# Issuing each group's first phase-B step one iteration earlier, ahead of the previous group's second projection

## The chip, the cores and the metric

The program runs on all 8 cores of one Trainium2 chip. Each core works alone on its own 2048 rows; the cores exchange nothing. The metric is device time in microseconds of the slowest core, the median of the runs.

## What is computed

One transformer layer on x of shape (2, 8192, 1024), 16 heads of 64, float32. The reference, cut to what matters:

```python
q = x @ Wq.T + bq ; k = x @ Wk.T + bk ; v = x @ Wv.T + bv   # rope on q and k over the head axis
ctx = softmax(q k^T within 256 positions each way) @ v
a   = ctx @ Wo.T + bo
x1  = layernorm(x + a)
xd  = fp6_quantise_dequantise(x1, blocks of 32)   # wd likewise from the weight
f   = xd @ wd.T + bias
out = layernorm(x1 + f)
```

## The kernel before

A core makes 16 row tiles of 128 rows. Every projection is done in bf16 pairs (a high and a low part, three matmuls for one product). Phase A, which the change leaves alone, computes q, k, v and attention and spills the context (ctx) to HBM. Phase B, the part from about 1980 us on, takes the tiles in 8 groups `gi` of two tiles (`ti` 0 and 1). For one group it has these steps:

- **`b_oproj(gi)`** (L1016): the projection with Wo. 192 matmuls of 256 columns on PE into four PSUM places in `pb[2]`, `pb[3]`, `psE`, `psO`; ACT evacuates them with the bias into `afm[gi % 3]`.
- **`b_front(gi)`** (L1031): per tile and half, 4 PE transposes of `afm[gi % 3]` into `pb[half]`, then one DVE add (L1046) of that bank onto `xres[gi % 2]`, which holds x. So 16 transposes and 4 adds of 512 columns, two PSUM banks in turn; bank `pb[0]` is free for tile 1 only when the add of tile 0 has read it.
- **`b_ln1_quant_steps(gi)`** (L1048): the first layernorm of both tiles, step by step in turn (the sums on ACT, small operations and the final one on DVE, written to `z1`), then the quantisation of tile 0 and after it of tile 1 (all on DVE, 13 operations each, last one writes `xdt[ti]`).
- **`b_ffn(gi)`** (L1077): first `b_ffn_transp(ti)` for both tiles: per half, 4 transposes of `xdt` into `pb[half]`, ACT writes `xdf_hi`, DVE writes `xdf_lo` (`split_evac`, L298). All halves share one dependency record `xdf_b`, so ACT's next `xdf_hi` waits for DVE's last `xdf_lo`. Then 192 matmuls into `psE`, `psO`, `pb[2]`, `pb[3]`; ACT evacuates into `afm` (dependency record `ffm_b`, one for all).
- **`b_tail_steps(gi)`** (L1091): per tile 8 transposes of the ffn result through `pb[0]` and `pb[1]`, two DVE adds onto `z1` (L1109), the second layernorm, the output DMA on the POOL queue.

The order on every engine is the order in which Python records the operations (`Prog.op`); `finalize` turns dependencies into semaphore waits, and each engine works its list in that order. The list of phase B is made by the loop at L1129: front of the group, its layernorm and quantisation steps in turn with the tail steps of the group before (one step of each at a time), then the loads of the coming groups on the SP queue, the Wo projection of group `gi + 2`, and the ffn of the group. The two lists that are interleaved begin, in pairs: layernorm sum of tile 0 (ACT) and tail transposes with add, half 0; layernorm sum of tile 1 (ACT) and tail transposes with add, half 1; square of tile 0 (ACT) and tail sum (ACT); and so on.

The loads on the SP queue are `b_xres_loads` (two of 512 KB, L1008) and `b_ctx_loads` (four of 256 KB, L998).

Of the kernel before, what the change touches and what calls it, by code (L numbers as in the profile page):

```python
# [14 lines left out]
NT = 16  # L15
# [169 lines left out]
def build_nc():  # L185
# [75 lines left out]
    def transp(in_ap, out_ap, idn, reads, writes):  # L261
        P.op("pe", lambda e, a=in_ap, o=out_ap, i=idn: e.transpose(o, a, i),  # L262
             reads=list(reads), writes=list(writes))
# [6 lines left out]
    def tt(eng, out_ap, a_ap, b_ap, opk, reads, writes):  # L270
        P.op(eng, lambda e, o=out_ap, a=a_ap, b=b_ap, k=opk:
             e.tensor_tensor(o, a, b, op=k),  # L272
             reads=list(reads), writes=list(writes))
# [29 lines left out]
    def strided(t_ap, off, dims):  # L303
        return bass.AP(t_ap.tensor, t_ap.offset + off,
                       [list(t_ap.ap[0])] + [list(d) for d in dims])
# [390 lines left out]
    def proj2(w_hi, w_lo, fm_w_b, bias_n, src_hi_fn, src_lo_fn, src_bufs,  # L696
              dst_ap_fn, dst_bufs, banks=None):
        if banks is None:
            banks = ((pb[2][:, 0:512], pbuf[2]), (pb[3][:, 0:512], pbuf[3]))
        if len(banks) == 2:  # L700
            banks = banks + banks
        for half in range(2):
            for bi in range(2):
                jcs = (half * 4 + 2 * bi, half * 4 + 2 * bi + 1)
                bank, bank_b = banks[half * 2 + bi]
                first = True
                for kc in range(8):
                    for ji, jc in enumerate(jcs):
                        wsl = slice(kc * D + jc * 128, kc * D + (jc + 1) * 128)
                        po = bank[:, ji * 256:(ji + 1) * 256]  # L710
                        last = kc == 7 and ji == 1
                        mm(w_hi[:, wsl], src_hi_fn(kc), po, first, False,
                           [fm_w_b] + list(src_bufs), [bank_b])
                        mm(w_lo[:, wsl], src_hi_fn(kc), po, False, False,
                           [fm_w_b] + list(src_bufs), [bank_b])
                        mm(w_hi[:, wsl], src_lo_fn(kc), po, False, last,
                           [fm_w_b] + list(src_bufs), [bank_b])
                        first = False
            for bi in range(2):
                jcs = (half * 4 + 2 * bi, half * 4 + 2 * bi + 1)  # L720
                bank, bank_b = banks[half * 2 + bi]
                for ji, jc in enumerate(jcs):
                    act(dst_ap_fn(jc), bank[:, ji * 256:(ji + 1) * 256],
                        AF.Identity, bias_fm[bias_n][:, jc:jc + 1], 1.0,
                        [bank_b, bias_fm_b[bias_n]], dst_bufs)
# [272 lines left out]
    def b_ctx_loads(gi):  # L998
        cs = gi % NBS
        coff = cs * 2 * D  # L1000
        for ti in range(2):
            t = 2 * gi + ti
            for scr, dstt in ((ctx_scr_hi, ctx_hi), (ctx_scr_lo, ctx_lo)):
                dma_load("sp", dstt[:, coff + ti * D: coff + (ti + 1) * D],
                         scr[t * 128:(t + 1) * 128, :],
                         [ctx_scr_b[t]], [ctxs_b[cs]])

    def b_xres_loads(gi):  # L1008
        gs = gi % 2
        goff = gs * 2 * D  # L1010
        for ti in range(2):
            t = 2 * gi + ti
            dma_load("sp", xres[:, goff + ti * D: goff + (ti + 1) * D],
                     xp[(t + 2) * 128:(t + 3) * 128, :], [], [xres_b[gs]])

    def b_oproj(gi):  # L1016
        cs = gi % NBS
        coff = cs * 2 * D
        proj2(wo_hi, wo_lo, wo_fm_b, "bo",
              lambda kc, coff=coff: strided(ctx_hi[:], coff + kc * 128,  # L1020
                                            [[D, 2], [1, 128]]),
              lambda kc, coff=coff: strided(ctx_lo[:], coff + kc * 128,
                                            [[D, 2], [1, 128]]),
              [ctxs_b[cs]],
              lambda jc, cs=cs: strided(afm[:], cs * 2 * D + jc * 128,
                                        [[D, 2], [1, 128]]),
              [afm_b[cs]],
              banks=((pb[2][:, 0:512], pbuf[2]), (pb[3][:, 0:512], pbuf[3]),
                     (psE[:, 0:512], psE_b), (psO[:, 0:512], psO_b)))

    def b_front(gi):  # L1031
        gs = gi % 2
        cs = gi % NBS
        goff = gs * 2 * D
        for ti in range(2):
            aoff = cs * 2 * D + ti * D
            for half in range(2):
                bank = pb[half]
                for c4 in range(4):
                    jc = half * 4 + c4  # L1040
                    transp(afm[:, aoff + jc * 128: aoff + (jc + 1) * 128],
                           bank[:, c4 * 128:(c4 + 1) * 128], ident[:],
                           [afm_b[cs], ident_b], [pbuf[half]])
                sl_x = xres[:, goff + ti * D + half * 512:
                            goff + ti * D + (half + 1) * 512]
                tt("dve", sl_x, bank[:], sl_x, ALU.add,  # L1046
                   [pbuf[half], xres_b[gs]], [xres_b[gs]])
    def b_ln1_quant_steps(gi):  # L1048
        gs = gi % 2
        goff = gs * 2 * D  # L1050
        lns = [layernorm_steps(
            xres[:, goff + ti * D: goff + (ti + 1) * D], xres_b[gs],
            z1[:, goff + ti * D: goff + (ti + 1) * D],
            [z1_b[gs * 2 + ti]], sl=gs * 2 + ti) for ti in range(2)]
        st = [f for ab in zip(lns[0], lns[1]) for f in ab]
        for ti in range(2):
            st += quantize.steps(z1[:, goff + ti * D: goff + (ti + 1) * D],
                                 z1_b[gs * 2 + ti],
                                 xdt[:, ti * D:(ti + 1) * D], [xdt_b[ti]])
        return st  # L1060

    def b_ffn_transp(ti):
        for half in range(2):
            bank = pb[half]
            for c4 in range(4):
                kc = half * 4 + c4
                transp(xdt[:, ti * D + kc * 128: ti * D + (kc + 1) * 128],
                       bank[:, c4 * 128:(c4 + 1) * 128], ident[:],
                       [xdt_b[ti], ident_b], [pbuf[half]])
            split_evac(bank[:], pbuf[half],  # L1070
                       xdf_hi[:, ti * D + half * 512:
                              ti * D + (half + 1) * 512],
                       xdf_lo[:, ti * D + half * 512:
                              ti * D + (half + 1) * 512],
                       [xdf_b])

    def b_ffn(gi):  # L1077
        for ti in range(2):
            b_ffn_transp(ti)
        ffm_off = (gi % NBS) * 2 * D  # L1080
        proj2(wf_hi, wf_lo, wf_fm_b, "bf",
              lambda kc: strided(xdf_hi[:], kc * 128, [[D, 2], [1, 128]]),
              lambda kc: strided(xdf_lo[:], kc * 128, [[D, 2], [1, 128]]),
              [xdf_b],
              lambda jc, o=ffm_off: strided(afm[:], o + jc * 128,
                                            [[D, 2], [1, 128]]),
              [ffm_b],
              banks=((psE[:, 512:1024], psE_b), (psO[:, 512:1024], psO_b),
                     (pb[2][:, 0:512], pbuf[2]), (pb[3][:, 0:512], pbuf[3])))
# [36 lines left out]
    b_oproj(0)  # L1126
    b_ctx_loads(1)
    b_oproj(1)
    for gi in range(NT // 2):  # L1129
        b_front(gi)  # L1130
        sA = b_ln1_quant_steps(gi)
        sB = b_tail_steps(gi - 1) if gi > 0 else []
        for x in range(max(len(sA), len(sB))):
            if x < len(sA):
                sA[x]()
            if x < len(sB):
                sB[x]()
        if gi + 1 < NT // 2:
            b_xres_loads(gi + 1)
        if gi + 2 < NT // 2:  # L1140
            b_ctx_loads(gi + 2)
            b_oproj(gi + 2)
        b_ffn(gi)
    for f in b_tail_steps(NT // 2 - 1):
        f()
# [115 lines left out]
```

How the kernel before makes its waits and increments, by code:

```python
    def emit(self, eng_obj, eng_name, sems):  # L161
        for o in self.ops:
            if o.eng != eng_name:
                continue
            for k, v in o.waits:
                eng_obj.wait_ge(sems[k], v)
            if o.build is None:
                continue
            inst = o.build(eng_obj)
            if o.need_inc:
                inst.then_inc(sems[o.sem_key], 16 if o.is_dma else 1)
```

## Time and profile before

| what | us |
|---|---|
| median of 2 runs, slowest core | 2631.31 |
| the profiled execution, its own time | 2631.83 |
| its span on the slowest core (core 2), which is the core of the profile | 2630.3 |
| spans of the 8 cores | 2621.1 to 2630.3 |
| matmuls of PE busy (share of the span) | 1836.9 (70%) |
| DVE busy | 799.7 (30%) |
| ACT busy | 668.4 (25%) |

The busy shares are over the whole program. Phase A, up to about 1920 us, is mostly PE; the eight groups of phase B lie between about 2022 and 2622 us, and the groups 1 to 6 repeat one pattern of about 73 us. "Span" is from first to last instruction of a core. The trace shows one execution.

### The profile page before, as it was taken

Reading aid. Unit: us, or ns where it says so; the run is one execution under the profiler, and the core shown is the slowest. Engines: PE = TensorE matmul, PEld = TensorE weight load, DVE = VectorE, ACT = ScalarE, POOL = GpSimd, SP = SyncE. Lnnn points to the kernel's source line nnn. Section 1 sums busy time; section 2 is a strip of 40 time slices with the busy share of each in tenths; the row PEclk is TensorE's granted clock in tenths of the full one; section 3 lists DMA queues with packets and bytes.
Section 4 is the critical chain, followed back from the end, with each engine's and each line's share of the span. In section 5 each row is a group of like instructions: output and inputs, shape, how many; then the busy total and the mean of one; then the engine's idle time right before and its main releaser. Section 6 shows DMA issues by size and latency. Waiting matters only on the chain.

```text
span 2630.3 us, 36226 instructions; the slowest of 8 cores (2621.1 to 2630.3 us)
## 1 busy us (share of the span) xinstructions
PE 1836.9 (70%) x14760; PEld 1503.4 (57%) x14760; DVE 799.7 (30%) x1157; ACT 668.4 (25%) x1154; POOL 58.2 (2%) x92
## 2 busy tenths in 40 slices
PE   2212168978978978888789789788739767667444
PEld 2201157866756757767667567577527556556333
DVE  2466601022122021121221220211221455555443
ACT  1213311132132232222331322322312212222221
POOL 0001100000000000000000000000000000000000
PEclk9999579989988999999999889999859888888777
DMA  4102210000000000000000000000042011110000
GB/s 131 48 23 76 61 33 17 17 9 17 9 17 9 9 25 9 9 17 9 9 17 9 17 9 9 9 9 1 9 144 81 25 49 49 49 49 33 17 17 17
DMA packets 23710, 77.01 MB, mean 29 GB/s; under 512 B 3701, under 2 KB 4085, under 8 KB 23290
## 3 DMA queue, kind: packets, MB, share of 16 engines
q1 hardware_dynamic: 14842, 45.32, 5.5%
q0 software_dynamic: 7552, 25.17, 3.4%
q10 hardware_dynamic: 1152, 4.19, 0.5%
q8 instruction: 119, 1.95, 0.3%
q14 instruction: 45, 0.37, 0.0%
HBM read 53.71 MB, written 20.97 MB: 28 GB/s over the span
## 4 chain that ended last, share of the span: by engine, by line
PE 57%; DVE 21%; issue 9%; ACT 7%; DMA 5%; DVEq 1%; ACTq 0%; SPq 0%; POOL 0%; POOLq 0%
PE pb L257 43%; PE psE L258 5%; DVE probs L272 3%; PE pb L262 3%; PE psE L257 3%; ACT probs L267 3%; PE psO L258 2%; PE psO L257 2%; DVE x_hi L272 2%; DVE qscW1b L272 1%; ACT lnsc L267 1%; DVE ctxF L272 1%; DVE zb_sb L286 1%; DVE xdf_lo L272 1%; DMA wf_scr_hi<-wfst_hi 1%
## 5 line engine op out<-in xcount | busy, mean ns | idle before, releaser
L257 PE MATMUL pb<-probs,v_tm 128*65 128x128 f32 x2560 | 390.9, 302 | 193.3 <-DVE probs L272 193.3
L257 PEld LDWEIGHTS pb<-probs,v_tm 128*65 128x65 f32 x2560 | 309.2, 152 | 245.9 <-issue 229.1
L272 DVE TENSOR_TENSOR probs<-probs,m 128x512 f32<-128x512 f32 x128 | 88.1, 688 | 653.4 <-ACT probs L267 653.4
L267 ACT ACTIVATE probs<-psE,killb_sb 128x512 f32<-128x512 f32 x192 | 131.8, 686 | 283.4 <-PE psE L258 280.1
L257 PE MATMUL pb<-x_hi,wk_hi 128*128 128x256 bf16 x640 | 183.6, 287 | 24.4 <-DVE v_tm L692 22.7
L262 PE MATMUL pb<-ident,xdt 128*128 128x128 f32 x192 | 45.8, 399 | 199.4 <-DVE xdf_lo L272 104.8
L257 PE MATMUL pb<-x_hi,wk_lo 128*128 128x256 bf16 x640 | 183.1, 286 | 0.0
L257 PE MATMUL pb<-x_lo,wk_hi 128*128 128x256 bf16 x640 | 182.9, 286 | 0.0
L257 PE MATMUL pb<-x_hi,wv_hi 128*128 128x256 bf16 x640 | 174.5, 273 | 0.0
L257 PE MATMUL pb<-x_lo,wv_hi 128*128 128x256 bf16 x640 | 174.5, 273 | 0.0
L257 PE MATMUL pb<-x_hi,wv_lo 128*128 128x256 bf16 x640 | 174.5, 273 | 0.0
L286 DVE COPY v_tm<-pb 128x512 f32<-128x512 f32 x40 | 27.6, 691 | 464.0 <-PE pb L262 461.7
L258 PE MATMUL psE<-q_fm,k_fm 64*128 64x128 f32 x1536 | 155.5, 327 | 0.0
L262 PEld LDWEIGHTS pb<-ident,xdt 128*128 128x128 f32 x192 | 32.7, 204 | 212.7 <-issue 212.7
L258 PEld LDWEIGHTS psE<-q_fm,k_fm 64*128 64x128 f32 x1536 | 114.5, 210 | 54.2 <-issue 54.2
L257 PE MATMUL pb<-x_hi,wq_hi 128*128 128x256 bf16 x512 | 140.2, 274 | 0.0
L257 PE MATMUL pb<-x_hi,wq_lo 128*128 128x256 bf16 x512 | 140.1, 274 | 0.0
L257 PE MATMUL pb<-x_lo,wq_hi 128*128 128x256 bf16 x512 | 140.0, 273 | 0.0
L267 ACT ACTIVATE probs<-psO,killb_sb 128x512 f32<-128x512 f32 x128 | 87.7, 685 | 101.6 <-PE psO L258 101.6
L267 ACT ACTIVATE k_fm<-pb,fm_bk 128x256 f32<-128x256 f32 x80 | 37.9, 473 | 233.7 <-PE pb L257 230.0
L262 PE MATMUL pb<-ident,wraw 128*128 128x128 f32 x128 | 31.0, 423 | 93.6 <-DVE wraw L272 57.8
L258 PE MATMUL psO<-q_fm,k_fm 64*128 64x128 f32 x1024 | 95.0, 309 | 0.0
(173 smaller groups left out, 3323.3 us busy)
## 6 DMA issues: line engine op xcount, KB each, us to landing
x_tm<-xp SPq DMA_DIRECT2D x20, 512.0 KB, 3.6
xres<-xp SPq DMA_DIRECT2D x16, 512.0 KB, 4.2
out<-outs POOLq DMA_DIRECT2D x16, 512.0 KB, 3.1
wraw<-wq SPq DMA_DIRECT2D x8, 512.0 KB, 3.4
wraw<-wf SPq DMA_DIRECT2D x8, 512.0 KB, 5.2
ctx_scr_hi<-cxh POOLq DMA_DIRECT2D x16, 256.0 KB, 3.0
ctx_scr_lo<-cxl POOLq DMA_DIRECT2D x16, 256.0 KB, 3.0
xdt<-wo SPq DMA_DIRECT2D x8, 512.0 KB, 3.5
```

The source lines that it names most:

```text
L257: e.matmul(c, a, b, start=s1, stop=s2) if t is None else
L258: e.matmul(c, a, b, start=s1, stop=s2, tile_position=t),
L262: P.op("pe", lambda e, a=in_ap, o=out_ap, i=idn: e.transpose(o, a, i), reads=list(reads), writes=list(writes))
L267: a=accum: e.activation(o, i, f, bias=b, scale=s, accum_out=a),
L272: e.tensor_tensor(o, a, b, op=k),
L286: P.op(eng, lambda e, o=out_ap, i=in_ap: e.tensor_copy(o, i), reads=list(reads), writes=list(writes))
```

## The change

`b_front` leaves the head of the loop. Group 0's is recorded before the loop, which is the same place in the order. The front of group `gi + 1` is recorded in iteration `gi`, after the Wo projection of group `gi + 2` (where there is one) and ahead of the ffn of group `gi`. Nothing else is changed: no operation is added, removed or resized.

```diff
     b_oproj(0)
     b_ctx_loads(1)
     b_oproj(1)
+    b_front(0)
     for gi in range(NT // 2):
-        b_front(gi)
         sA = b_ln1_quant_steps(gi)
         sB = b_tail_steps(gi - 1) if gi > 0 else []
         for x in range(max(len(sA), len(sB))):
@@ -1140,6 +1140,8 @@
         if gi + 2 < NT // 2:
             b_ctx_loads(gi + 2)
             b_oproj(gi + 2)
+        if gi + 1 < NT // 2:
+            b_front(gi + 1)
         b_ffn(gi)
     for f in b_tail_steps(NT // 2 - 1):
         f()
```

## Rows read from the trace of the kernel before

**Rows 1.** The page, busy tenths of the span in 40 slices.
```profile
PE   2212168978978978888789789788739767667444
...
DVE  2466601022122021121221220211221455555443
...
PEclk9999579989988999999999889999859888888777
```

**Rows 2.** Waits of PE, 2025 to 2610 us: waited for, total us, times, longest.
```profile
PE pb L262 <- DVE xdf_lo L272: 104.8, 16, 13.0
PE pb L262 <- DVE xdt L272: 70.5, 8, 25.3
```

**Rows 3.** Busy time by stretch of one group, 2210 to 2283 us; columns in its first line.
```profile
core 2: us, PE busy (x) PEld busy (x) DVE busy (x) ACT busy (x) POOL busy (x), PEclk, DMA share, GB/s
2210.24:2215.86 5.62, 2.18 (x8) 1.44 (x8) 2.76 (x5) 1.79 (x3) 0.00 (x0) 0.50 0.00 0
2215.86:2238.41 22.55, 22.52 (x192) 19.56 (x193) 0.00 (x0) 2.84 (x6) 0.00 (x0) 0.93 0.00 1
2238.41:2244.30 5.89, 4.18 (x30) 2.89 (x28) 4.12 (x7) 2.76 (x5) 0.00 (x0) 1.00 0.02 4
...
2267.00:2283.30 16.30, 1.71 (x8) 1.34 (x8) 14.93 (x18) 1.49 (x3) 0.00 (x0) 0.60 0.11 31
```

**Rows 4.** Timeline of ACT, 2305 to 2320 us: start, us, engine, line, operation.
```profile
2312.72 1.04 ACT L267 ACTIVATE afm<-pb,fm_bf 128x256 f32<-128x256 f32 x2 [4.20 <-PE pb L257]
2316.54 1.06 ACT L267 ACTIVATE lnsc<-xres 128x1024 f32<-128x1024 f32 x1 [2.78 <-DVE xres L272]
...
2319.92 1.06 ACT L267 ACTIVATE lnsc<-z 128x1024 f32<-128x1024 f32 x1
```

**Rows 5.** Timelines after the last ffn, 2606 to 2612 us.
```profile
2607.31 1.04 ACT L267 ACTIVATE afm<-pb,fm_bf 128x256 f32<-128x256 f32 x2 [4.20 <-PE pb L257]
2610.88 1.06 ACT L267 ACTIVATE lnsc<-z 128x1024 f32<-128x1024 f32 x1 [2.53 <-DVE z L272]
...
2608.49 1.07 PE L262 MATMUL pb<-ident,afm 128*128 128x128 f32 x8 [1.28 <-ACT afm L267]
...
2609.23 0.69 DVE L272 TENSOR_TENSOR z<-pb,z 128x512 f32<-128x512 f32 x1 [24.86 <-PE pb L262]
```

**Rows 6.** Timelines of DVE and PE, front and tail adds, 2312 to 2320 us.
```profile
2313.17 0.69 DVE L272 TENSOR_TENSOR xres<-pb,xres 128x512 f32<-128x512 f32 x1 [24.37 <-PE pb L262]
2314.03 0.69 DVE L272 TENSOR_TENSOR xres<-pb,xres 128x512 f32<-128x512 f32 x1 [0.17 <-DVE xres L272]
...
2314.01 0.63 PE L262 MATMUL pb<-ident,afm 128*128 128x128 f32 x4 [0.51 <-DVE xres L272]
```

**Rows 7.** Timelines of ACT and PE around the same place, 2268 to 2290 us.
```profile
2271.03 0.60 ACT L267 ACTIVATE xdf_hi<-pb 128x512 bf16<-128x512 f32 x1 [3.04 <-PE pb L262]
2284.13 0.60 ACT L267 ACTIVATE xdf_hi<-pb 128x512 bf16<-128x512 f32 x1 [12.50 <-DVE xdf_lo L272]
...
2284.13 1.08 PE L262 MATMUL pb<-ident,xdt 128*128 128x128 f32 x4 [12.34 <-DVE xdf_lo L272]
```

**Rows 8.** Timeline of DVE, 2282 to 2290 us.
```profile
2282.15 1.23 DVE L272 TENSOR_TENSOR xdt<-qscW0b,qsW_scb 128x1024 f32<-128x1024 f32 x1
2283.30 0.68 DVE L272 TENSOR_TENSOR xdf_lo<-pb,xdf_hi 128x512 bf16<-128x512 f32 x1
2284.89 0.69 DVE L272 TENSOR_TENSOR xdf_lo<-pb,xdf_hi 128x512 bf16<-128x512 f32 x1 [0.92 <-PE pb L262]
```

**Rows 9.** A first bank of transposes at half clock and its reader, PE and ACT.
```profile
2490.99 1.94 PE L262 MATMUL pb<-ident,xdt 128*128 128x128 f32 x8 [25.33 <-DVE xdt L272]
...
2492.17 0.60 ACT L267 ACTIVATE xdf_hi<-pb 128x512 bf16<-128x512 f32 x1 [13.83 <-PE pb L262]
```

**Rows 10.** SP queue's timeline, one pair of xres loads; the page's DMA issues, their landing.
```profile
2255.48 3.92 SPq L252 DMA_DIRECT2D xres<-xp  x2
...
xres<-xp SPq DMA_DIRECT2D x16, 512.0 KB, 4.2
```

**Rows 11.** The chain: 48 matmuls at full clock; shortest and longest of eight cold starts.
```profile
2149.80 5.24 PE psO L257 x48
...
2363.00 6.80 PE psE L257 x48
...
2510.15 8.28 PE psE L257 x48
```

**Rows 12.** Busy time by stretch where PE only transposes Wo (same columns as rows 3).
```profile
1935.00:1940.00 5.00, 3.44 (x15) 2.32 (x14) 2.08 (x3) 1.97 (x4) 0.00 (x0) 0.50 0.56 185
1940.00:1945.00 5.00, 3.27 (x14) 2.16 (x13) 2.08 (x3) 1.81 (x4) 0.00 (x0) 0.50 0.44 126
```

## The prediction

> **What bounds the kernel now.** I read the page's 40 slices first, then PE's waits in phase B, then a table of one group's stretches, and last the timelines at the two places that the change touches. The slices [rows 1] show that PE carries phase A (7 to 9 tenths) and that in the last quarter PE falls to 4 to 7 tenths while DVE rises to 5: there no engine is full, so a chain between engines sets the time. The waits [rows 2] say where PE stands: 104.8 us in front of its transposes for DVE's xdf_lo, 70.5 us for DVE's xdt. Both are the end of quantisation.
>
> The stretches of one group [rows 3] give the loop. From 2267.0 to 2283.3 DVE is 14.93 us busy of 16.30 and PE only 1.71: the quantisation alone counts, and PE has long finished the Wo projection. Then 5.6 us of `b_ffn_transp`, in which PE, ACT and DVE hand each half on; then 22.55 us of ffn matmuls, in which DVE does nothing; then 5.89 us of front and tail transposes and adds; then DVE's long stretch again. So the loop is one closed chain: DVE (layernorm, quantisation), ffn transposes, ffn matmuls on PE, the last evacuation on ACT, and back. It sums to 73.06 us, the sum of that table. A microsecond counts if and only if it lies on this chain.
>
> **The change, part by part.** Nothing is removed or added; per group 16 transposes and 4 adds change their place, 7 times (groups 1 to 7; group 0's front keeps its place). It leaves one place of the chain and enters another.
>
> *Where it leaves: the end of the ffn.* Today ACT ends its last ffn evacuation at 2312.72 + 1.04 = 2313.76 and starts the layernorm sums at 2316.54, having waited 2.78 us for the front's adds [rows 4]. After the change these adds lie an iteration back, and ACT can go on at once: 2.78 us. Is something else late next? The fourth operation in ACT's order is the tail's sum (lnsc<-z), the first that needs new data; it starts 3.38 us after the first sum (2319.92 - 2316.54) [rows 4]. It needs both tail adds. The last group, which has no front behind its ffn, shows exactly the coming situation: ACT's evacuation ends at 2608.35, the first tail add starts at 2609.23, and the tail's sum starts at 2610.88, 2.53 us after the evacuation [rows 5]. 2.53 is less than 3.38, so the tail's transposes and adds stay hidden behind ACT's three layernorm operations, and the whole 2.78 us is gained. Everything behind it on DVE (which today waits for these sums) moves with it. I take a gain of 2.8 per group; bounds: 0, if something that I don't see holds ACT, and 3.5, the four front adds at their pitch of 0.86 (2314.03 - 2313.17) [rows 6]; I stay at 2.8, since it is this very wait.
>
> *Where it enters: between quantisation and the ffn transposes.* On PE the move looks free, because PE idles 12.34 us there [rows 7]. But DVE's list is in order too, and there the four adds come behind the whole quantisation and ahead of the four xdf_lo. That DVE doesn't take work early is visible: xdf_hi of the first half was written at 2271.03 to 2271.63 [rows 7], yet its xdf_lo ran at 2283.30, behind the quantisation [rows 8], 11.7 us later. And the banks: the front's transposes of tile 0 fill `pb[0]` and `pb[1]` ahead of time, those of tile 1 wait for the adds of tile 0, and `b_ffn_transp(0)`, whose transposes and first ACT step today run hidden in the quantisation (the 2271.03 row), waits for the adds of tile 1. With S as the start of the first xdf_lo today (2283.30):
>
> - first add at S, second at S + 0.86 (the pitch).
> - PE begins tile 1's half 0 at S + 0.83 (2284.13 - 2283.30 [rows 7, 8]); at half clock a bank can be read 1.18 us after its first transpose starts (2492.17 - 2490.99 [rows 9]), so the third add starts at S + 2.01 and ends at S + 2.70.
> - PE can start the ffn transposes of tile 0, half 0, 0.15 us after that (today xdf_lo ends at 2283.98 and PE starts at 2284.13 [rows 7, 8]), at S + 2.85; tile 1's second front bank, ready to start at S + 1.69 and 1.94 / 2 long at most [rows 9], is through by S + 2.7 and doesn't delay them.
> - ACT starts xdf_hi at S + 2.85 + 1.18 = S + 4.03, and xdf_lo follows 0.76 later (2284.89 - 2284.13), at S + 4.79.
>
> From there the three remaining halves go as today at 1.6 each (2284.89 - 2283.30 [rows 8]). The loss is 4.8 us per group. Lower bound: with transposes at full clock, where a bank can be read 0.74 us after its first transpose starts (2608.49, in front of the add at 2609.23 [rows 5]), the same count gives 0.83 + 0.74 = 1.57, raised by the pitch to 1.72, then + 0.69 + 0.15 + 0.74 + 0.76 = 4.05. Upper bound: one more bank at half clock in the line, 4.8 + 1.18 = 6.0. I take 4.8, because PE is at 0.50 in that stretch [rows 3] and will have idled as long.
>
> *Other queues.* The front now needs x earlier, so the xres loads count. They are issued right after the layernorm of the group before last has read the buffer: the pair at 2255.48 [rows 10] is for group 5, whose front will be wanted at about 2357. A hundred microseconds are cover enough; without it the two loads, 3.92 for their issue and 4.2 to land [rows 10], would cost some 8 us. SP's and POOL's lists don't change. ACT's list doesn't change either. Behind PE's new wait stand only ffn transposes, which need the same DVE anyway; the Wo projection is ahead of it, hidden as today.
>
> *Sum.* 4.8 - 2.8 = +2.0 us per group, seven times: +14.0 us. The profiled execution took 2631.83, 0.5 more than the median of 2631.31; on the median's scale the forecast is 2645.3.
>
> *The clock.* The ffn matmuls start at half clock every time, after the 12 us of idle PE. 48 of them take 5.24 us at full clock and between 6.80 and 8.28 at the start of an ffn (eight cases, mean 7.59) [rows 11]. So 1.6 to 3.0 us per group hang on when the clock rises, 2.35 in the mean. The change puts 8 more transposes in the gap before the ffn, 16 within 4 us. If they made it rise ahead of the ffn, 7 x 2.35 = 16.5 us would come back. Against it: where PE only transposes Wo, 3.3 us busy of each 5, the granted clock stays at 0.50 [rows 12].
> The Trainium skill's page "TensorE: Matmul & The Clock Gate", Part 1 (What's actually happening), says that the ratio follows how busy PE has been, which speaks for such a gain; its Part 4 (PE-mode transpose) says that the full clock does not engage for transposes, which speaks against it. By the first the sum would be near -8, by the second it stays +14; the rows on Wo stand with the second, though less dense than the coming burst.
>
> **The rivals.**
> - *The transposes raise the clock (not slower).* Place: just ahead of the ffn matmuls. It decides once the rise comes before the first ffn matmul: then the loss is 4.05 instead of 4.8 and 2.35 more is saved, net -1.1 per group, 2631.3 - 7.7 = 2623.6. Half of it would end near 2635. For it: denser work than in rows 12. Against it: those rows.
> - *The front is hidden after all (faster).* If the four adds found room in DVE's idle ahead of the end of quantisation, only the gain would stand: 2631.3 - 7 x 2.8 = 2611.7. The 1.4 us idle of 16.3 [rows 3] and the order of the list speak against it, the 11.7 us wait of xdf_lo as well.
> - *No gain at the ffn's end.* If the tail's transposes, which now wait for the last evacuation (as in rows 5), become what ACT waits for, the loss stands alone: 2631.3 + 7 x 4.8 = 2664.9. Against it 2.53 < 3.38.
> - *Slower by over 2%* would need 7.5 us net per group, more than the worst loss with no gain (6.0); only a late xres load in every group would do it.
>
> **How the numbers follow.** The forecast's case, +9 (4.05 - 2.8 a group) to +22 (6.0 - 2.8): 0.74, its own range 2640 to 2654, some 3 us more on either side for where the clock happens to rise. Clock raised: 0.12 (half of it above 2634). Hidden front: 0.06. No gain: 0.07. Over 2% slower: 0.01. The range 2634 to 2655 leaves out about 0.2. A measurement of this kernel tells about 2%, 53 us, from no change. All cases but the last lie within it: faster 0.01, same 0.97, slower 0.02.
>
> **What the profile after would show.** Right, if: DVE has the four xres adds directly behind the last xdt operation, with a gap between second and third; the first xdf_lo starts 4.8 us after that operation's successor starts; PE's last-ffn pattern (1.28 us idle for ACT's afm) stands behind every ffn; ACT has no wait between the ffn evacuation and the first lnsc<-xres; the period is about 75 us. The step on the clock is wrong if the first 48 ffn matmuls take under 6.8 us. The forecast as a whole is wrong if xres adds appear before the end of quantisation, or ACT still waits at the first or fourth layernorm operation.

## The result

| | before | after |
|---|---|---|
| median of all runs, us | 2632.5 (10 runs) | 2645.33 (11 runs) |
| undisturbed runs, us | 2631.3 to 2633.7 | 2641.3 to 2645.5 |
| the profiled execution, its own time | 2631.83 | 2642.08 |
| its span on the slowest core | 2630.3 (core 2) | 2640.5 (core 4) |

Both medians include executions in which one die or both ran at a lower clock, and every comparison below leaves these out; that the median after, 2645.33, is the forecast of 2645.3 almost to the digit is therefore chance. The ratio of after to before is 1.0043, 95% interval 1.0031 to 1.0054: 8 to 14 us slower, which the interval tells from nothing but which lies within the 2% that counts as the same.

The place where the front went, in the profile after. The timeline of core 4, 2361 to 2374 us (DVE, with PE and ACT beside it); its columns are start, duration, engine, line, operation and the idle time before it:

```profile
2361.79 1.23 DVE L272 TENSOR_TENSOR xdt<-qscW0b,qsW_scb 128x1024 f32<-128x1024 f32 x1
2362.93 0.68 DVE L272 TENSOR_TENSOR xres<-pb,xres 128x512 f32<-128x512 f32 x1
...
2363.76 1.95 PE L262 MATMUL pb<-ident,afm 128*128 128x128 f32 x8 [16.49 <-DVE xres L272]
2363.78 0.69 DVE L272 TENSOR_TENSOR xres<-pb,xres 128x512 f32<-128x512 f32 x1 [0.17 <-DVE xres L272]
2364.95 0.69 DVE L272 TENSOR_TENSOR xres<-pb,xres 128x512 f32<-128x512 f32 x1 [0.48 <-PE pb L262]
...
2365.79 1.95 PE L262 MATMUL pb<-ident,xdt 128*128 128x128 f32 x8
2365.82 0.69 DVE L272 TENSOR_TENSOR xres<-pb,xres 128x512 f32<-128x512 f32 x1 [0.17 <-PE pb L262]
2366.98 0.60 ACT L267 ACTIVATE xdf_hi<-pb 128x512 bf16<-128x512 f32 x1 [19.44 <-PE pb L262]
2367.75 0.69 DVE L272 TENSOR_TENSOR xdf_lo<-pb,xdf_hi 128x512 bf16<-128x512 f32 x1 [1.24 <-PE pb L262]
```

The first add starts where the first xdf_lo stood before [rows 8], 1.14 us behind the start of the last xdt. PE has waited 16.49 us and only then makes tile 1's banks, at half clock (eight transposes in 1.95 us). The first xdf_lo starts at 2367.75, 4.82 us behind the first add. The first xdf_hi, which before was written 11.7 us ahead of its need [rows 7], is now on the path (ACT waited 19.44 us for it).

The place that it left, ACT at the end of the same group's ffn:

```profile
2396.35 1.04 ACT L267 ACTIVATE afm<-pb,fm_bf 128x256 f32<-128x256 f32 x2 [4.20 <-PE pb L257]
2397.29 1.05 ACT L267 ACTIVATE lnsc<-xres 128x1024 f32<-128x1024 f32 x1
...
2400.65 1.06 ACT L267 ACTIVATE lnsc<-z 128x1024 f32<-128x1024 f32 x1
```

The wait of 2.78 us [rows 4] is gone. The layernorm sum starts 0.94 us after the evacuation began, where before it was 3.82, a gain of 2.88. The tail's sum still follows 3.36 us later, so nothing new holds it.

The waits of PE from 2025 to 2620 us show the trade (what waited, for what, total, times, longest); they answer to rows 2:

```profile
PE pb L262 <- DVE xres L272: 127.3, 7, 30.0
...
PE pb L262 <- DVE xdf_lo L272: 24.1, 16, 12.1
...
PE pb L262 <- ACT afm L267: 10.3, 8, 1.3
```

**The account.** Both traces can be split exactly. Take the time from the start of the last xdt of one group to that of the next, for seven intervals, and take out of each the first 48 ffn matmuls of the group (in both traces the 48 behind them take 5.24 us every time, so it is in the first 48 that the rise of the clock counts; the chain shows them as one piece). Before, the rest is 66.08 to 66.10 us, once 66.39; after, it is 68.03 or 68.04, once 68.32. (The longer one stands at the same interval on all eight cores; after, an ACT xdf_hi starts 0.28 us late in it. Why is not shown.) So the order costs 1.95 us a group, 4.82 lost and 2.88 won, and the sums over seven are:

| us, group 0 to group 7 | before | after | difference |
|---|---|---|---|
| rest of the loop | 462.9 | 476.5 | +13.6 |
| first 48 ffn matmuls | 53.7 | 51.6 | -2.1 |
| whole stretch | 516.7 | 528.2 | +11.5 |

The first and the last of the seven after, from the chain in order of time (those of before are rows 11):

```profile
2070.62 8.30 PE psE L257 x48
...
2523.69 7.07 PE psE L257 x48
```

Before, these pieces jump between 6.80 and 8.28; after, they run down steadily 8.30, 7.56, 7.31, 7.19, 7.12, 7.09, 7.07, and the loop's period settles at 75.1 us. The -2.1 comes from where the loop meets the rise of the clock, not from the two places that the change touches.

The other cores of the same two executions bear this out. The rest is the same on all eight, 66.1 before and 68.0 after. The seven pieces of 48 sum to 52.1 to 53.7 before and 48.5 to 51.6 after; on cores 2, 5 and 7 after they start at 6.7 and rise, but they too are at 7.05 or 7.06 at the end. So the clock gives something back on every core, and how much differs with how the loop starts: 2.1 us between the two slowest cores, 0.5 to 5.1 when each core is compared with itself.

### The profile page after: what moved, and what is told of

It is laid out like the page before. It is cut to its first block, busy times and chain, and to the rows that moved or that the text cites. A ratio compares the mean times of both kernels' runs of the same rounds, so it can differ in the third digit from the quotient of the medians.

```text
span 2640.5 us, 36212 instructions; the slowest of 8 cores (2630.4 to 2640.5 us)
## 1 busy us (share of the span) xinstructions
PE 1834.1 (69%) x14760; PEld 1503.2 (57%) x14760; DVE 800.0 (30%) x1157; ACT 667.5 (25%) x1154; POOL 58.1 (2%) x92
## 3 DMA queue, kind: packets, MB, share of 16 engines
q8 instruction: 119, 1.95, 0.3%
## 4 chain that ended last, share of the span: by engine, by line
PE 57%; DVE 21%; issue 9%; ACT 7%; DMA 5%; DVEq 1%; ACTq 0%; SPq 0%; POOL 0%; POOLq 0%
PE pb L257 42%; PE psE L258 4%; PE pb L262 3%; DVE probs L272 3%; PE psE L257 3%; ACT probs L267 3%; PE psO L258 2%; PE psO L257 2%; DVE x_hi L272 2%; DVE qscW1b L272 1%; DVE ctxF L272 1%; DVE zb_sb L286 1%; ACT lnsc L267 1%; DVE x_lo L272 1%; DVE xdf_lo L272 1%
## 5 line engine op out<-in xcount | busy, mean ns | idle before, releaser
L262 PE MATMUL pb<-ident,afm 128*128 128x128 f32 x256 | 42.7, 314 | 151.4 <-DVE xres L272 128.1
L258 PEld LDWEIGHTS psE<-q_fm,k_fm 64*128 64x128 f32 x1536 | 113.1, 207 | 53.7 <-issue 53.7
L262 PEld LDWEIGHTS pb<-ident,afm 128*128 128x128 f32 x256 | 32.2, 160 | 160.3 <-issue 159.0
```

What stands on the lines that cost most here:

```text
L258: e.matmul(c, a, b, start=s1, stop=s2, tile_position=t),
```

## The experiments

Four runs shared one chip and its runs of before, four more another. Beside the ratio of each I give the account above from its profile, which is finer. The rest of the loop repeats to 0.05 us on all eight cores of a run, apart from up to three intervals that are longer (by 0.5 at most); the interval of a ratio reaches 6 to 12 us to either side in all. All edits are on the kernel before. In runs 2, 3, 4, 7 and 8 `b_front(gi)` is gone from the head of the loop and `b_front(0)` stands ahead of it, as in the change; the diffs show the rest, cut to what matters. `front_transp` and `front_add` are the two halves of the body of `b_front`, for one bank at a time.

**1. No front at all for groups 1 to 7.** This kernel leaves out the residual sum of these groups, and so the result is not the layer's.

```diff
-        b_front(gi)
+        if gi == 0:
+            b_front(gi)
```

> The kernel before, with b_front left out for groups 1 to 7 (16 transposes and 4 adds each; the residual sum of these groups is left out of the output). It is the common floor of both places. Theory (the front costs only what it holds up on the chain, 2.88 us a group in the old place and 4.83 in the new one): 7 x 2.88 = 20 below before, 2611, some 3 either way for the clock. Rival 1 (the front's price in the old place is its whole stretch, four adds at 0.86 and the first bank, over 4 us): 2631 - 7 x 4.2 = 2602. Rival 2 (ACT or the tail becomes late instead, the front was covered): 2631.

Ratio 0.9919 (0.9893 to 0.9944), which is 2610 on before's 2631.3. Rest of the loop 63.20 us in four of the seven intervals and 63.46 to 63.57 in three. Against before's 66.08 the old place costs 2.88, against after's 68.03 the new one 4.83. Rivals 1 and 2, 2602 and 2631, fall, the first at 2603 to 2617 only just by the ratio but clearly by the account: the price of the front before was the wait that ACT showed, not the length of its four adds.

**2. Adds behind the ffn transposes, transposes in four idle banks.**

```diff
             b_oproj(gi + 2)
+        if gi + 1 < NT // 2:
+            for i in range(4):
+                front_transp(gi + 1, i, fr_spare)
...
             b_ffn_transp(ti)
+        if gi + 1 < NT // 2:
+            for i in range(4):
+                front_add(gi + 1, i, fr_spare)
```

(`fr_spare` are the lower halves of `psE` and `psO`, `pb[2]` and `pb[3]`; the lower and upper halves of `psE` and `psO` get dependency records of their own.)

> Front of the next group split: its 16 transposes after the Wo projection into four PSUM banks that are idle there (psE and psO lower halves, pb2, pb3), its 4 adds on DVE behind the ffn's last xdf_lo, while PE runs the ffn matmuls. Theory (the new place is bad only because the adds stand between quantisation and xdf_lo and because pb0 and pb1 are taken from the ffn transposes): both are gone, the gain of 2.88 a group stays, 2611, equal to the run without a front. Rival (an early front costs in itself, by PE work ahead of the ffn or by DVE work beside it): at least 1 us a group remains, 2618 or more, and near 2643 if it is all of the loss.

Ratio 0.9927 (0.9899 to 0.9955), 2612. Rest of the loop 63.19, the same as without a front. DVE of its slowest core at the hand-over:

```profile
2347.13 1.23 DVE L272 TENSOR_TENSOR xdt<-qscW0b,qsW_scb 128x1024 f32<-128x1024 f32 x1
2348.27 0.68 DVE L272 TENSOR_TENSOR xdf_lo<-pb,xdf_hi 128x512 bf16<-128x512 f32 x1
...
2353.08 0.69 DVE L272 TENSOR_TENSOR xdf_lo<-pb,xdf_hi 128x512 bf16<-128x512 f32 x1 [0.92 <-ACT xdf_hi L267]
2353.69 0.68 DVE L272 TENSOR_TENSOR xres<-psE,xres 128x512 f32<-128x512 f32 x1
```

The first xdf_lo is back at 1.14 us behind the last xdt, and the adds run while PE has its ffn matmuls. The rival wanted at least 1 us a group to remain; the account leaves none of it, while the ratio alone, at most 2619, would not exclude its 2618. An early front costs nothing in itself; where its adds stand in DVE's list is what costs.

**3. The front inside the ffn matmuls, in its own two banks.** `proj2` calls `after_bank` behind each 48 matmuls; the ffn gives it `fill`.

```diff
+                if after_bank is not None:
+                    after_bank(half * 2 + bi)
...
+        def fill(n):
+            if gi + 1 < NT // 2 and n < 2:
+                for i in (2 * n, 2 * n + 1):
+                    front_transp(gi + 1, i, fr_own)
+                    front_add(gi + 1, i, fr_own)
```

> Front of the next group in its own banks pb0 and pb1, tile 0 behind the first 48 ffn matmuls, tile 1 behind the second 48. Adds hidden on DVE, transposes not hidden on PE. Theory: 16 transposes at 0.11 to 0.13 us each lie on the chain, 1.7 to 2.1, against a gain of 2.88: net -0.8 to -1.2 a group, 2623 to 2626. Rival (a bank handover on PE as in the place of the change: PE waits for an add between tile 0 and tile 1): + 1.5 more, at or above 2633.

Ratio 0.9970 (0.9933 to 1.0007), 2623. Rest of the loop 64.97, 1.11 below before, so 1.77 us of transposes are on the path. PE goes from matmuls to transposes and back with no gap (start to start 0.87 us for eight transposes, twice a group):

```profile
2364.67 0.27 PE L257 MATMUL psE<-xdf_lo,wf_hi 128*128 128x256 bf16 x1
2364.78 1.04 PE L262 MATMUL pb<-ident,afm 128*128 128x128 f32 x8
2365.65 0.27 PE L257 MATMUL psO<-xdf_hi,wf_hi 128*128 128x256 bf16 x1
```

By the ratio alone this run can't be told from before; the account can, and it rules out the rival's extra handover.

**4. The place of the change, but with four idle banks.** As run 2, with the four `front_add` directly behind the four `front_transp`.

> As the change, but the front's transposes go into four idle banks; the adds keep the place of the change, between quantisation and xdf_lo. It separates the two parts of the loss of 4.83 a group. Theory: only four adds at a pitch of 0.86 remain, 3.44; the ffn transposes of tile 0 and the first xdf_hi are hidden again. Net 3.44 - 2.88 = +0.56 a group, 2635. Rival 1 (banks don't matter, the hidden ffn transposes were hidden anyway): 2643 to 2645 as the change. Rival 2 (all of the loss is the bank handover, the adds are covered): 2611.

Ratio 1.0008 (0.9986 to 1.0029), 2633. Rest of the loop 66.41 or 66.42 (once 66.69): +0.33 a group, which makes the adds cost 3.2 (0.33 and the 2.88 won at the other place) and leaves 1.62 of 4.83 for the banks. DVE, slowest core:

```profile
2358.24 1.23 DVE L272 TENSOR_TENSOR xdt<-qscW0b,qsW_scb 128x1024 f32<-128x1024 f32 x1
2359.39 0.68 DVE L272 TENSOR_TENSOR xres<-psE,xres 128x512 f32<-128x512 f32 x1
...
2361.97 0.69 DVE L272 TENSOR_TENSOR xres<-pb,xres 128x512 f32<-128x512 f32 x1 [0.17 <-DVE xres L272]
2362.58 0.68 DVE L272 TENSOR_TENSOR xdf_lo<-pb,xdf_hi 128x512 bf16<-128x512 f32 x1
```

I had expected 3.44 for four adds at a pitch of 0.86. It is three pitches, 2.58, and 0.61 from the last add to xdf_lo, which doesn't depend on it. Both rivals fall: banks matter, and so do the adds.

**5. The clock by itself.** The Wo projection of group gi+2 is cut: 80 matmuls, ffn transposes of tile 0, 84 matmuls, transposes of tile 1 half 0, 8 matmuls, half 1, 20 matmuls, then the ffn (`run(a, b)` issues matmuls a to b - 1, with a, b, c = 80, 164, 172; `evs[3]` is the last of its evacuations on ACT). It is the same work in another order, with the front in its old place; the halves of `psE` and `psO` have records of their own, as in run 2.

```diff
+        run(0, a)
+        xd_transp(0, 0)
+        xd_transp(0, 1)
+        run(a, b)
+        xd_evac(0, 0)
+        xd_transp(1, 0)
+        run(b, c)
+        xd_evac(0, 1)
+        xd_evac(1, 0)
+        xd_transp(1, 1)
+        run(c, 192)
+        xd_evac(1, 1)
+        evs[3]()
```

> The kernel before, with the Wo projection of group gi+2 cut in pieces that PE works in its own idle time: 80 matmuls as today, 84 behind the ffn transposes of tile 0, 8 between and 20 behind those of tile 1 (groups 0 to 5 have such a projection; 6 and 7 stay). Same work, the front in its old place. It prices the clock alone. Theory (the start of the ffn at half clock costs 1.6 to 3.0 us a group because PE stood idle ahead of it): the first 48 ffn matmuls of groups 0 to 5 take 5.24 instead of 45.5 / 6, 14 us less in all, 2617. Rival 1 (the clock is at half there whatever PE does ahead of it): 2631. Rival 2 (the pieces push the ffn back by more than they give): above 2631.

Ratio 0.9939 (0.9911 to 0.9968), 2615. Rest of the loop 66.05 to 66.07 in five of seven, the same as before: all that changed on the chain is the first 48 matmuls. The 48 matmuls of group 2, from the chain, and PE's granted clock (the number ahead of the last two) just before the ffn and in its start:

```profile
2210.70 5.40 PE psE L257 x48
...
2205.00:2210.70 5.70, 4.31 (x36) 3.55 (x37) 2.86 (x5) 2.10 (x4) 0.00 (x0) 1.00 0.00 0
2210.70:2216.10 5.40, 5.40 (x50) 4.85 (x51) 0.00 (x0) 0.64 (x2) 0.00 (x0) 1.00 0.00 0
```

Before, the same two stretches of group 1 stand like this:

```profile
2136.00:2141.50 5.50, 2.17 (x8) 1.44 (x9) 2.62 (x4) 1.79 (x3) 0.00 (x0) 0.50 0.01 1
2141.50:2149.80 8.30, 8.28 (x50) 6.35 (x51) 0.00 (x0) 0.00 (x0) 0.00 (x0) 0.64 0.01 2
```

The seven pieces of 48 sum to 40.5 us against 53.7: 5.40 in each of groups 0 to 5 (5.24 had been expected), on all eight cores, and 8.07 in group 6, which has no projection to fill with. Both rivals fall.

**6. One dependency record for each half of xdf.**

```diff
-    xdf_b = Buf("xdf")
+    xdf_b = [Buf(f"xdf{i}") for i in range(4)]
...
-                       [xdf_b])
+                       [xdf_b[2 * ti + half]])
```

> The kernel before, with one dependency record for each half of xdf_hi and xdf_lo instead of one for all four. It prices the hand-over between quantisation and ffn, where the change puts its adds. Theory (the four steps of 1.6 us are made by the shared record): xdf_hi of tile 0, half 1, is written ahead of time, the chain is two xdf_lo, then one bank of transposes, xdf_hi, two xdf_lo: about 4.5 instead of 5.65 us, -1.1 a group, 2622. Rival (the two banks set it, not the record): 2631.

Ratio 0.9934 (0.9889 to 0.9979), 2614, with an interval, 2602 to 2626, that holds the expected 2622 and excludes the rival's 2631. The rest of the loop is 64.92 to 64.94, 1.16 below before, as expected; the 48 matmuls sum to 49.9 instead of 53.7, and these 3.9 us had not been forecast. They are no scatter of one core: all eight have 48.6 to 50.1 here and 52.1 to 53.7 before. The hand-over on DVE, which before is four steps of 1.6 us:

```profile
2350.93 1.28 DVE L272 TENSOR_TENSOR xdf_lo<-pb,xdf_hi 128x512 bf16<-128x512 f32 x2
2353.71 0.69 DVE L272 TENSOR_TENSOR xdf_lo<-pb,xdf_hi 128x512 bf16<-128x512 f32 x1 [1.50 <-PE pb L262]
2354.57 0.69 DVE L272 TENSOR_TENSOR xdf_lo<-pb,xdf_hi 128x512 bf16<-128x512 f32 x1 [0.16 <-ACT xdf_hi L267]
```

**7. Runs 2 and 6 together.**

> The run with four spare banks and late adds, and one record per half of xdf. Theory (both savings lie at different places of the chain and add up): 2611.7 - 8 x 1.1 = 2603. Rival (DVE's late adds now meet something): 2608 or more.

Ratio 0.9897 (0.9858 to 0.9935), 2604. Rest of the loop 62.02 in four of seven (up to 62.39): 4.06 below before, against 2.88 + 1.16 = 4.04. They add up. (The ratio alone, 2594 to 2614, would not exclude the rival's 2608.)

**8. All three, with the pieces of the Wo projection in the two banks that are left.** The front's transposes come first, directly behind the tail; the projection's four parts use the upper halves of `psE` and `psO` in turn; cuts at 80, 170 and 174.

> Late adds from four spare banks, one record per half of xdf, and the Wo projection in pieces in PE's idle time (in the two banks that are left). Theory: 2603 - 14 = 2589. Rival (with fewer banks the pieces wait for ACT's evacuations, or PE is late for the ffn transposes): 2600 or more.

Ratio 0.9825 (0.9797 to 0.9854), median 2588.44: faster than before by 1.5 to 2.0% and the best version found; the rival's 2600 falls. Its 48 matmuls at the start of an ffn take 5.24 in groups 0 to 5, rest of the loop 61.86. The granted clock in the hand-over of group 2, and in its ffn:

```profile
2197.50:2201.60 4.10, 3.30 (x30) 3.08 (x31) 2.88 (x6) 1.19 (x2) 0.00 (x0) 1.00 0.00 0
2201.60:2222.70 21.10, 21.10 (x194) 18.68 (x191) 2.43 (x4) 3.80 (x8) 0.00 (x0) 1.00 0.00 1
```

The accounts side by side, from the profiled execution of each (us):

| run | rest of the loop, one group | against before | 48 matmuls, sum of 7 | whole stretch |
|---|---|---|---|---|
| before | 66.08 | | 53.7 | 516.7 |
| after | 68.03 | +1.95 | 51.6 | 528.2 |
| 1 no front | 63.20 | -2.88 | 54.3 | 497.7 |
| 2 spare banks, late adds | 63.19 | -2.89 | 56.6 | 500.1 |
| 3 inside the ffn | 64.97 | -1.11 | 49.7 | 504.8 |
| 4 spare banks, early adds | 66.41 | +0.33 | 53.0 | 518.2 |
| 5 filled PE | 66.06 | -0.02 | 40.5 | 503.2 |
| 6 xdf records | 64.92 | -1.16 | 49.9 | 504.4 |
| 7 = 2 and 6 | 62.02 | -4.06 | 52.4 | 487.6 |
| 8 all three | 61.86 | -4.22 | 39.0 | 473.2 |

## Why the prediction was right

- **Where the front leaves, 2.8 a group:** right. 2.88 in after's trace and in run 1. That the tail would stay hidden (2.53 against 3.38) held: the tail's sum starts 3.36 us after the first sum, with no gap of its own. PE's 1.3 us in front of ACT's afm, eight times, is the pattern of rows 5 behind every ffn, as foretold.
- **Where it enters, 4.8 a group:** right in size and in its steps. Counted from S, the trace gives adds at 0, 0.85, 2.02 and 2.89, xdf_hi at 4.05, xdf_lo at 4.82, for a forecast of 0, 0.86, 2.01, 4.03 and 4.79. Run 4 shows that the step has two parts, 3.2 for the adds and 1.62 for the two shared banks, and run 2 that both go away when adds and banks are moved.
- **DVE works its list in order, so idle PE time is no cover:** right. The rival in which the front is hidden needs what run 2 provides, other banks and a later place on DVE; with these it gives just the 2612 that was worked out for it.
- **Loads:** no row of after's waits in the loop has an engine waiting for an xres load; the early front is covered, as worked out.
- **The sum:** +14.0 forecast; +13.6 is what the order costs in the trace. The time came out at a ratio worth +11.3 (8 to 14) because the clock's phase gave back 2.1. The prediction allowed 3 us for this on either side; that it came out within them on the slowest core is luck, for on cores 5 and 7 the pieces of 48 gave back over 4 us against before.
- **The transposes and the clock:** the argument was half wrong. I took the rows on Wo to mean that transposes leave the granted clock at 0.50. In groups 1, 2 and 3 of the seven with a moved front it does rise on this core, with nothing but transposes ahead of it since the end of the Wo projection (on cores 2, 5 and 7 it rises in none). The stretches of group 1:

```profile
2139.00:2141.00 2.00, 1.92 (x10) 1.43 (x8) 0.88 (x2) 0.48 (x1) 0.00 (x0) 0.50 0.00 0
...
2142.00:2143.00 1.00, 0.63 (x4) 0.42 (x4) 0.10 (x1) 0.60 (x1) 0.00 (x0) 1.00 0.00 0
2143.00:2145.00 2.00, 0.63 (x4) 0.42 (x4) 1.08 (x2) 0.60 (x1) 0.00 (x0) 0.97 0.00 0
2145.00:2147.00 2.00, 0.00 (x0) 0.00 (x0) 0.81 (x2) 0.60 (x1) 0.00 (x0) 0.50 0.02 4
```

The column ahead of the last two is the granted clock: 0.50, then 1.00, then 0.50 again before the ffn starts at 2147.23. So the step of the rival that failed is not the rise but that it would last: PE is 0.63 us busy of the 2 us from 2143 and idle in the next 2, the clock is back at 0.50, and the ffn starts at half clock in all eight groups, on all eight cores. The sign that the prediction had named, 48 matmuls under 6.8 us, is absent on this core (7.07 at the least); on cores 2, 5 and 7 two of the early groups have 6.72 to 6.78, though the clock rises there inside the ffn and not ahead of it, so the sign was set too close to the 6.73 to 6.80 that the shortest pieces have before.

The Trainium skill, "TensorE: Matmul & The Clock Gate", Part 4 (PE-mode transpose), says that the full clock doesn't engage for transposes. The rows of group 1 differ, and the measurement decides.

## What to carry to other kernels

Idle time of one engine is cover only for that engine's part of a step: before moving a step, look where each of its operations lands in the list of every other engine, and whose PSUM banks it takes while it waits. Here the transposes fitted into 16 us of idle PE, but the four adds landed between the two operations on which the whole loop turns; with the transposes in four idle banks and the adds 5 us later, the same early front is worth 20 us over before (run 2). The links of a closed chain could be priced in advance from the timeline, 4.79 for 4.82 and 2.8 for 2.88 here, though in run 4 four equal steps were counted where the fourth is shorter, 3.44 for 3.19. What was not priced is where the loop meets the rise of TensorE's clock, and that is 2 to 4 us here.

## What the runs showed of the hardware that I had not expected

- In group 1 after, the granted clock rose from 0.50 to 1.00 with transposes alone on PE and was back at 0.50 from 2145, still ahead of the matmuls (the rows above). In transposes of Wo, 3.44 and 3.27 us busy of 5, it was at 0.50 [rows 12].
- The start of the ffn at half clock makes this loop settle into one period after the change: 76.33, 75.88, 75.35, 75.23, 75.16, 75.12, 75.11 us. Before, the period goes up and down between 72.9 and 74.7. With the rest of the loop taken out, that alone is a difference of 2.1 us between before and after, and of 3.9 between before and run 6.
- With the Wo projection in PE's idle time (run 5) the ffn of groups 0 to 5 starts at a granted clock of 1.00; ahead of group 2's, PE was 4.31 us busy of 5.70. Before, with 2.17 busy of 5.50 ahead of group 1's, it starts at 0.50. That is 13 us over six groups (32.4 against 45.5).
